# LoRA through p = x A^T and one extra pass per front slice, the front weight split once, and an x load moved to another queue

**Profiler page.** The page is one execution under the profiler, slowest core; times in us unless marked ns, Lnnn a source line. Parts: engine busy times, 40 slices in busy tenths (PEclk is TensorE's granted clock), DMA queues, the critical chain, the costliest instruction groups (busy, mean ns, idle before and its releaser), DMA issues.

```text
span 449.5 us, 6019 instructions
## 1 busy us (share of the span) xinstructions
PE 428.8 (95%) x1958; PEld 348.4 (78%) x1958; DVE 270.8 (60%) x376; ACT 240.0 (53%) x450; POOL 146.0 (32%) x308
## 2 busy tenths in 40 slices
PE   8999987999999996999999989999999999999992
PEld 7888865777887885788888778888778888878881
DVE  4866477897487863676154767515576723464555
ACT  5725333588894755455751645584264558233431
POOL 3390173020022002722005663101666200287324
PEclk9999999999999997999999999999999999999997
DMA  7763643377243302000002500000340000022002
GB/s 258 301 242 101 224 176 135 141 256 260 93 187 142 120 2 93 0 0 1 1 0 104 194 11 0 1 1 1 144 162 0 0 0 0 0 96 93 1 1 93
DMA packets 12876, 40.87 MB, mean 91 GB/s; under 512 B 1842, under 2 KB 1842, under 8 KB 11828
## 3 DMA queue, kind: packets, MB, share of 16 engines
q1 hardware_dynamic: 12420, 37.42, 23.0%
q10 hardware_dynamic: 432, 3.15, 1.7%
HBM read 34.79 MB, written 5.77 MB: 90 GB/s over the span
## 4 chain that ended last, share of the span: by engine, by line
issue 44%; PE 23%; POOL 16%; DVE 7%; DMA 4%; ACT 2%; SPq 1%; POOLq 1%; DVEq 0%; ACTq 0%
PE bank L1031 12%; PE bank L1044 9%; POOL root L473 4%; POOL raw L494 3%; DMA a_pool<-stage_l 2%; DVE bias L814 1%; POOL raw L500 1%; POOL var L471 1%; POOL var L476 1%; POOL corr L472 1%; POOL rstd L477 1%; DMA gb<-in_gb_rows 1%; PE bank L1177 1%; ACT h_h L537 1%; DVE work L854 1%
## 5 line engine op out<-in xcount | busy, mean ns | idle before, releaser
L1031 PE MATMUL bank<-stage_h,z_h 128*128 128x512 f32 x192 | 78.0, 406 | 3.8 <-DVE z_l L955 3.8
L1031 PE MATMUL bank<-stage_h,z_l 128*128 128x512 f32 x192 | 76.4, 398 | 0.0
L1031 PE MATMUL bank<-stage_l,z_h 128*128 128x512 f32 x192 | 76.0, 396 | 0.0
L713 ACT ACTIVATE bank<-work 128x512 f32<-128x512 f32 x64 | 38.3, 599 | 57.3 <-DVE work L949 28.8
L471 POOL TENSOR_TENSOR var<-sumsq,eps_sum 128x2 f32<-128x2 f32 (+1 forms) x33 | 7.8, 237 | 185.8 <-ACT bank L713 185.8
L949 DVE SCALAR_TENSOR_TENSOR work<-bank,rstd,bias 128x512 f32<-128x512 f32 x48 | 36.0, 750 | 47.1 <-PE bank L1031 46.5
L704 ACT ACTIVATE z_h<-bank 128x512 fp32r<-128x512 f32 x48 | 28.6, 596 | 49.2 <-PE bank L1177 49.2
L1031 PE MATMUL bank<-x_h,mb_h 128*128 128x512 f32 x128 | 50.5, 394 | 0.2
L1031 PE MATMUL bank<-x_h,mb_l 128*128 128x512 f32 x128 | 50.0, 391 | 0.0
L1031 PE MATMUL bank<-x_l,mb_h 128*128 128x512 f32 x128 | 49.8, 389 | 0.0
L1031 PEld LDWEIGHTS bank<-stage_h,z_h 128*128 128x128 f32 x192 | 36.7, 191 | 11.1 <-DVE z_l L955 4.5
(11 more groups left out here) (158 smaller groups left out, 936.5 us busy)
## 6 DMA issues: line engine op xcount, KB each, us to landing
raw<-in_ent SPq DMA_DIRECT2D x24, 512.0 KB, 3.7
work<-in_ent SPq DMA_DIRECT2D x8, 512.0 KB, 3.8
raw<-in_xr SPq DMA_DIRECT2D x4, 1024.0 KB, 5.7
out<-raw SPq DMA_DIRECT2D x16, 256.0 KB, 2.5
raw<-in_path SPq DMA_DIRECT2D x6, 512.0 KB, 3.1
amp<-in_xt ACTq DMA_DIRECT2D x3, 1024.0 KB, 4.9
fold<-in_ap SPq DMA_DIRECT2D x8, 256.0 KB, 6.0
amp<-in_wc SPq DMA_DIRECT2D x4, 256.0 KB, 5.6
```

The source lines that it names most:

```text
L713: nc.scalar.activation(bank[SQUARE_BANK][:, :], work[:, i, :], ACT.Square, accum_out=sumsq[:, n:n + 1]).then_inc(sq_done, 1)
L1031: last = nc.tensor.matmul(dst, a, b, start=n == 0, stop=n == len(passes) - 1)
```

**Timings so far.**

| what | value |
|---|---|
| time, median of 3 runs | 450.82 us (450.11 to 451.67) |
| the profiled execution's own time | 451.35 us |
| its span | 449.5 us |
| TensorE (PE) busy | 428.8 us, 95% |
| VectorE (DVE) busy | 270.8 us, 60% |
| ScalarE (ACT) busy | 240.0 us, 53% |
| GpSimd (POOL) busy | 146.0 us, 32% |
| mean granted clock of TensorE | 0.986 |
| matmuls of the rank product (L1082) | 32, 15.3 us busy, 477 ns each |
| last split of h of batch 0 starts | 153.3 us |
| x of batch 1: load issued | 168.1 us |

**Task.**

```python
# x is (4, 512, 512); one adapter of 8 per batch, rank 16
H = einsum('btd,od->bto', x, W)
xa = einsum('btd,brd->btr', x, A[adapter_idx])
delta = einsum('btr,bor->bto', xa, Bm[adapter_idx])
c = H + delta * scalings[adapter_idx][:, None, None]      # the LoRA layer

amp = sigmoid(c @ amp_w + amp_b)
ph = tanh(c @ ph_w + ph_b) * pi
h = (cos(ph) + sin(ph)) * amp
for l in range(2):
    e = h @ ent_w[l] + ent_b[l]
    ent = e @ ent_pw[l] + ent_pb[l]
    h = layer_norm(h + ent, ln3_g[l], ln3_b[l])
    t = einsum('bsd,pdf->pbsf', h, path_w[l]) + path_b[l][:, None, None, :]
    mod = cos(phase[l]) + sin(phase[l])
    interf = sum(t * mod[:, None, None, :], axis=0)
    h = layer_norm(h + interf, ln4_g[l], ln4_b[l])
out = x + h
```

**Change tried.**

- Per batch, eight passes of 512 columns over x_h and x_l give p, with a stack of four 16-row parts of A (three high, one low) as weights: p_product. ScalarE and VectorE split p into p_stack.
- Each front slice gets one more pass, q_stack times p_stack, in its own bank. The rank products, their sums onto the fold and the splits of the sums per batch go.
- The fold is split once, at ent steps 4 to 7 (front_high, front_low); x of batch 0 is split at steps 8 to 11. The scale goes into the split of q. A is loaded by adapter and split straight into a_stack, without a pool in HBM; q keeps its pool.
- gb lies in a part of fold, and is loaded when the fold has been split. x of batch 1 is loaded by SyncE once h of batch 0 is split; x of batches 2 and 3 is still loaded by ScalarE. The q stack of a batch is loaded when the slices of the one before are done.
- The loops over the batches are written out on ScalarE, VectorE, TensorE and GpSimd.

```diff
         bias = sb("bias", [P, STAGES, D])
-        gb = sb("gb", [P, 2, D])
-        a_stack = sb("a_stack", [P, D], F32R)
+        a_stack = sb("a_stack", [P, B * KT, 4, RANK], F32R)
+        p_stack = sb("p_stack", [P, T], F32R)
+        a_raw = sb("a_raw", [P, B, KT * RANK])
         q_stack = sb("q_stack", [P, 2 * D], F32R)
...
         tile = [work[:, 2, :], work[:, 3, :]]
-        b_raw, a_raw = work[:, 2, :], work[:, 3, :]
-        lsum = [raw[:, 2, 0:D], raw[:, 2, D:2 * D]]
-
-
-        turn = [mod[:, 0, :], mod[:, 1, :], lsum[0], lsum[1]]
+        b_raw = work[:, 2, :]
+        gb = fold[:, KT - 1, :].rearrange("p (a b) -> p a b", a=2)
+
+
+        turn = [mod[:, 0, :], mod[:, 1, :], raw[:, 2, 0:D], raw[:, 2, D:2 * D]]
         turn_first = [mod[:, 0, :], mod[:, 1, :], mod[:, 0, :], mod[:, 1, :]]
         gates = [amp[:, m, :] for m in range(KT)]
         res = raw[:, 0:2, :].rearrange("p a (b c) -> p (a b) c", b=2)
-        lsum_first = tile
         late_h, late_l = stage_h[:, STAGES - 1, :, :], stage_l[:, STAGES - 1, :, :]
...
-        LORA_STEP = {6: 1, 7: 2, 8: 3, 9: 4, 10: 5, 11: 6, 12: 7, 13: 8}
-        LORA_LAG = 3
+        FOLD_AT, X_FIRST = RING, 2 * RING
+        P_STEP = 11
         SLICE_STEP = {1: 0, 2: 1, 3: 2, 5: 3, 6: 4, 8: 5, 9: 6, 10: 7}
...
         LAG = 2
-        LORA_AT = 5
+        P_AT = 6
         SPREAD_AT = {3: 2, 4: 3}
...
             sp.dma_start(b_raw, bt).then_inc(b_in, 16)
-            sp.dma_start(a_raw, aa).then_inc(a_in, 16)
             adapter = []
             def load_stack(bb):
-                q_rows, a_rows = [rows[bass.ds(adapter[bb], 1)].rearrange("o h r c -> (o h r) c")
-                                  for rows in (q_pool, a_pool)]
-                sp.dma_start(q_stack[0:2 * RANK, :].bitcast(F32), q_rows).then_inc(stack_in, 16)
-                sp.dma_start(q_stack[2 * RANK:3 * RANK, :].bitcast(F32), q_rows[0:RANK]).then_inc(stack_in, 16)
-                sp.dma_start(a_stack[0:RANK, :].bitcast(F32), a_rows[0:RANK]).then_inc(stack_in, 16)
-                sp.dma_start(a_stack[RANK:3 * RANK, :].bitcast(F32), a_rows).then_inc(stack_in, 16)
+                rows = q_pool[bass.ds(adapter[bb], 1)].rearrange("o h r c -> (o h r) c")
+                sp.dma_start(q_stack[0:2 * RANK, :].bitcast(F32), rows).then_inc(stack_in, 16)
+                for j in (2, 3):
+                    sp.dma_start(q_stack[j * RANK:(j + 1) * RANK, :].bitcast(F32), rows[0:RANK]).then_inc(stack_in, 16)
             for g, (kind, l, k) in enumerate(STEPS):
...
                     sp.dma_start(q_pool[:, 1], q_l.bitcast(F32)).then_inc(pooled, 16)
-                    sp.wait_ge(a_split, 2)
-                    sp.dma_start(a_pool[:, 0], am_h.bitcast(F32)).then_inc(pooled, 16)
-                    sp.dma_start(a_pool[:, 1], am_l.bitcast(F32)).then_inc(pooled, 16)
                 if g == RING - 1:
                     sp.wait_ge(small_in, 32)
                     for bb in range(B):
                         adapter.append(sp.value_load(idx_i[0:1, bb:bb + 1], min_val=0, max_val=NADAPT - 1))
+                    for bb in range(B):
+                        sp.dma_start(a_raw[:, bb, :], aa[bass.ds(adapter[bb], 1)].rearrange(
+                            "o p c -> (o p) c")).then_inc(a_in, 16)
                 if g == 2 * RING:
                     sp.wait_ge(const_done, 5)
-                    sp.wait_ge(pooled, 64)
+                    sp.wait_ge(pooled, 32)
                     load_stack(0)
             def batch(b, with_next):
-                if with_next:
-
-                    sp.wait_ge(l_mm, b * NSLICE + NSLICE)
-                    load_stack(b + 1)
+                if b + 2 < B:
+
+                    sp.wait_ge(s_mm, (b + 2) * NSLICE)
+                    load_stack(b + 2)
                 for i in range(NT):
...
                     sp.dma_start(res, xr[b + 1]).then_inc(res_in, 16)
-            sp.dma_start(gb[:, :, :], gb_rows.partition_broadcast(P)).then_inc(gb_in, 16)
-
+            sp.wait_ge(llo, KT)
+            sp.dma_start(gb, gb_rows.partition_broadcast(P)).then_inc(gb_in, 16)
+            sp.wait_ge(s_mm, NSLICE)
+            load_stack(1)
             sp.wait_ge(acc_done, acc_value(L * FT))
             sp.dma_start(res, xr[0]).then_inc(res_in, 16)
+            sp.wait_ge(hlo, KT)
+            sp.dma_start(amp[:, :, :], xt[1]).then_inc(x_in, 16)
             for b in range(B):
...
                     act.wait_ge(step_done, (st // 2 + 1) * FT)
-                if u == 0:
-                    act.wait_ge(llo, ITEMS)
                 if u >= 2:
...
                 stage_high(st, k)
-            def lora_high(bb, c, place):
-
-                act.wait_ge(lsum_done, bb * ITEMS + c)
-                k, q = lora_tile(c)
-                nc.scalar.activation(mb_h[:, k, q], place[c % 2], ACT.Copy).then_inc(lhi, 1)
+            def front_high(m):
+
+                act.wait_ge(q_mm, 2)
+                act.wait_ge(m_dve, m + 1)
+                nc.scalar.activation(mb_h[:, m, :], fold[:, m, :], ACT.Copy).then_inc(lhi, 1)
+
+            def p_high(bb, source):
+                act.wait_ge(p_mm, bb + 1)
+                nc.scalar.activation(p_stack[0:4 * RANK, :], source[0:4 * RANK, :], ACT.Copy).then_inc(p_hi, 1)
             def x_high(bb, k):
...
                 act.wait_ge(q_mm, h + 1)
-                nc.scalar.activation(q_h[:, h * D:(h + 1) * D], bank[h][:, :], ACT.Copy).then_inc(q_hi, 1)
-
-            act.wait_ge(scaled_a, 1)
-            nc.scalar.activation(am_h[:, :], a_raw, ACT.Copy).then_inc(a_split, 1)
+                nc.scalar.activation(q_h[:, h * D:(h + 1) * D], bank[h][:, :], ACT.Copy,
+                                     scale=col[:, SCALE:SCALE + 1]).then_inc(q_hi, 1)
+            act.wait_ge(a_in, B * 16)
+            adapters = a_raw[:, :, :].rearrange("p b (k r) -> p (b k) r", r=RANK)
+            for j in range(3):
+                nc.scalar.activation(a_stack[:, :, j, :], adapters, ACT.Copy).then_inc(a_split, 1)
             for k in range(RING, FT):
                 ent_split(0, k)
-                if k < 2 * RING:
-                    x_high(0, k - RING)
-                if k - LORA_LAG in LORA_STEP:
-                    lora_high(0, LORA_STEP[k - LORA_LAG], lsum_first)
+                if FOLD_AT <= k < FOLD_AT + KT:
+                    front_high(k - FOLD_AT)
+                if X_FIRST <= k < X_FIRST + KT:
+                    x_high(0, k - X_FIRST)
             def first_gate(s, place):
...
                     ent_split(1, k)
-                if FT + k - LORA_LAG in LORA_STEP:
-                    lora_high(0, LORA_STEP[FT + k - LORA_LAG], lsum_first)
+                if k == 0:
+                    p_high(0, bank[0])
                 if k == 2:
...
                     act.wait_ge(stage_done, STAGES * KT)
-                if with_next:
+                if 0 < b < B - 1:
                     act.wait_ge(hlo, b * KT + KT)
-                    act.dma_start(amp[:, :, :], xt[bass.ds(b + 1, 1)].rearrange(
-                        "a p k t -> (a p) k t")).then_inc(x_in, 16)
+                    act.dma_start(amp[:, :, :], xt[b + 1]).then_inc(x_in, 16)
                 seq = order(with_next)
...
                     if with_next:
-                        if LORA_AT <= pos < LORA_AT + NSLICE:
-                            lora_high(b + 1, pos - LORA_AT + 1, lsum)
+                        if pos == P_AT + 1:
+                            p_high(b + 1, bank[LORA_BANK])
                         if pos in X_AT:
                             x_high(b + 1, pos - X_AT[0])
-            batch(0, True, first=True)
-            with act.Fori(1, B - 1) as b:
-                batch(b, True)
-            batch(B - 1, False)
+            for b in range(B):
+                batch(b, b < B - 1, first=b == 0)
         @block.vector
...
                                                ALU.subtract).then_inc(stage_done, 1)
-            def lora_sum(bb, c, place, source):
-
-                k, q = lora_tile(c)
-                if c > 2:
-                    dve.wait_ge(llo, bb * ITEMS + c - 2)
-                dve.wait_ge(l_mm, bb * NSLICE + c)
-                nc.vector.tensor_tensor(place[c % 2], source, fold[:, k, q], ALU.add).then_inc(lsum_done, 1)
-
-            def lora_low(bb, c, place):
-                k, q = lora_tile(c)
-                dve.wait_ge(lhi, bb * ITEMS + c)
-                nc.vector.tensor_tensor(mb_l[:, k, q], place[c % 2], mb_h[:, k, q].bitcast(F32),
+            def front_low(m):
+                dve.wait_ge(lhi, m + 1)
+                nc.vector.tensor_tensor(mb_l[:, m, :], fold[:, m, :], mb_h[:, m, :].bitcast(F32),
                                         ALU.subtract).then_inc(llo, 1)
+
+            def p_low(bb, source):
+                dve.wait_ge(p_hi, bb + 1)
+                low = slice(2 * RANK, 3 * RANK)
+                nc.vector.tensor_tensor(p_stack[low, :], source[low, :], p_stack[low, :].bitcast(F32),
```

(127 more changed lines are left out.)

**Forecast.** TensorE, busy 95% of the span, was taken to bound the kernel almost everywhere, so added matmuls are paid and only its waits pay back: 450.8 + 7.1 - 4.5 - 6.2 - 2.2 = 445.0 us, between 441.5 and 449.0.

**Outcome.** New time over old: 0.9846, so faster.

The changed kernel takes 443.72 us (median of 4 runs, 443.67 to 444.04), the kernel before, beside it, 450.6 us. The ratio is 0.9846, with a 95% interval of 0.9827 to 0.9865: 1.5% faster. The profiled execution spans 441.9 us against 449.5 us, and the mean granted clock is 0.993 against 0.986.

The account below looks back on a forecast made before the run.

Parts of the forecast that it names:

- three stretches in which TensorE waited: Waits expected to go: streaming of layer 0's weights (4.5 us), x load in batch 0 (6.2), LoRA stack (2.2).
- Added matmuls: LoRA part of every batch: 8 more matmuls at 0.22 us, 1.8 us per batch, 7.1 us added for four batches.
- The ring of layer 0's weights: While layer 0's weights stream with batch 0's LoRA sums: VectorE paces the split-weight ring; 4.5 us over about 25 us goes.
- The late load of x: Batch 0: ScalarE issues the next x late; 3.4 us idle plus about 2.8 us at half clock, all 6.2 us goes.
- The stack's waits: Batches 1 and 2: 2.2 us of waits for the LoRA stack go, its load having a whole batch of lead.

**Why the prediction was right, and what it mis-sized.**

The prediction was 445.0 us, between 441.5 and 449.0; 443.72 us were measured. Its frame was right: TensorE is the limit, added matmuls are paid in full, and three stretches in which TensorE waited pay them back and more. That the sum came within 1.3 us is luck in part: it priced two of the three waits too low and the third too high, and those misses offset each other.

**The main cause.** The kernel became 1.5% faster because three waits of TensorE went: for the rank sums while the weights of layer 0 stream, for a late load of x at the start of batch 0, and for the LoRA stack in batches 1 and 2. The span became 7.6 us shorter although 32 matmuls came in (7.4 us at 0.23 us each), so the waits were worth about 15 us. This is shown by the kernel before with these three waits alone taken away (all but 0.7 us of the first) and its LoRA untouched: 437.6 us, 13 us below the 450.4 us of before and 6.1 us below the changed kernel.

**Added matmuls, predicted 7.1 us: right.** Eight more per batch, 0.23 us apart, make 1.85 us, for four batches 7.4 us. Between batches 1 and 2, and 2 and 3, the changed kernel takes 75.70 us each time, the kernel with the old LoRA and without the three waits 73.93 and 73.92 us. The Trainium skill, page "TensorE: Matmul & The Clock Gate", section "Wait — 56ns, not 53.3ns?", has 215.7 ns between the starts of matmuls of 512 columns at full clock; here they start 227 to 233 ns apart, and the measurement decides.

**The ring of layer 0's weights, predicted -4.5 us: the direction held, the size and the cause did not.** This is the step that failed. The stretch up to batch 0 became 5.49 us shorter although it holds 8 more matmuls, so some 7.3 us of waiting went, of which 0.6 us lie at the start and are no more than executions of the same code differ by (up to 1.05 us). The prediction took the loss from the counts of matmuls in two windows of 4 us, 16 and 14 instead of 19, and carried it over 25 us. Those counts give 5.5 us, not 4.5 (four matmuls of 0.22 us in every 4 us). What was there is five waits at the rank products (steps of up to 4.14 us, of which TensorE's matmuls need 2.97), one of 0.69 us at 86 us and smaller ones after it. And it held that VectorE's work paces the steps. In the step read closely (sum to sum 4.13 us) VectorE was idle for 1.05 us: ScalarE rounded a sum before it took the next block, VectorE split that block before the next sum, and the step was this round trip. With the rounding by ScalarE and the low part by VectorE one step later, and not one instruction less, the kernel took 445.7 us instead of 450.65 us. Only then was VectorE busy all the time (3.96 of 4 us), and part of that was operations drawn out beside GpSimd. The change cut this round trip by leaving the sums out, which also took the work away; within the changed kernel the two were not told apart.

**The late load of x, predicted -6.2 us: mis-sized, mostly by a wait beneath it.** The load was said to cost 3.4 us of idle time and 2.8 us of slow matmuls. Both went, and were 5.9 us together (3.4 and 2.5), but 1.0 us came back as the wait for the row sum of a bias, which the slow matmuls had hidden, so the stretch gave 4.90 us. With the load alone moved, the kernel before took 446.8 us instead of 450.65; with the load alone put back, the changed kernel took 447.6 instead of 443.7 us.

**The stack's waits, predicted -2.2 us: right, slightly more.** Batches 1 and 2 are 0.22 and 0.62 us longer with 1.85 us of matmuls more each, so 2.9 us went. The wait was a matter of the queue's order: the stack's four loads stood behind the stores of the batch before and the 1 MB load of the residual (issued from 254.17 us, wanted at 259.7 us, the last landed at 260.9 us, 5 us after its issue). Issued a batch ahead, with nothing in front of them, they landed in 2.0 to 2.6 us.

**The loops**, left out of the sum, cost nothing that the runs show: written out alone they gave 450.63 us against 450.65 us.

**What to carry to other kernels.**

When a change adds work to the engine that limits and still gains, ask which waits it took away on its way; here all three could be had by order alone, for 437.6 us. Where two engines hold up a third and yet each has idle time in every step, look at the timeline for a loop that goes through both in every step, and move one operation one step later before any work is taken out. When a wait is priced, look for the next one behind it: what was hidden (here 1.0 us of 5.9) comes out.

**What the runs showed of the hardware.**

- The wait of 3.3 to 3.4 us in batch 0 did not always have the same price. In four of the five profiles that have it, TensorE's granted clock fell to half behind it (1.2 GHz, matmuls 0.43 us apart); in one, the kernel before with two weight blocks issued ahead of the first stack, it stayed at 1.00 (2.4 GHz, 0.23 us apart). In that same profile a wait of 2.81 us at 52 us was followed by the half clock, while waits of 1.0 to 1.85 us left it at 1.00 in every profile. How long it stayed low varied too: the two groups of transposes around the wait were 10.34 us apart in the profile of before and 10.41 us with the rank sums rounded a step later (6.8 us at half the clock), 9.25 us with the loops written out and 9.17 us in the changed kernel with the late load put back (3.4 us at half the clock), 9.01 us where the clock stayed up, and 5.44 us wherever the wait was gone. So the price of such a wait is 3.6 to 5.0 us here, not one number.
- An operation of VectorE with two inputs in SBUF can take over twice its time beside GpSimd. In the kernel before with the rank sums rounded a step later, the update of the bias row took 1.78 us where it takes 0.75 alone, while GpSimd was in a product of its own (timeline):

```profile
65.09 1.57 POOL L455 TENSOR_TENSOR path_t<-path_t 128x512 f32<-128x512 f32 x1
65.43 1.78 DVE L814 SCALAR_TENSOR_TENSOR bias<-raw,col,bias 128x512 f32<-128x512 f32 x1
66.77 2.40 POOL L453 TENSOR_SCALAR path_t<-work,col 128x512 f32<-128x512 f32 x1
```

  The Trainium skill, page "SBUF — State Buffer", section "SBUF: two separate sides", says that the two engines share a pair of ports, and that a VectorE operation with two inputs in SBUF and a GpSimd operation that reads SBUF each hold it for the whole instruction while the other is fully blocked. These rows agree in the main: VectorE's operation ends only 0.55 us after GpSimd's first one, and GpSimd's next one, started before VectorE had ended, took 2.40 us where the same operation takes 1.57 us elsewhere. The one that starts second waits: in the kernel before, the update of the bias row at 69.40 us, begun 0.11 us ahead of GpSimd's operation, took its 0.75 us, and GpSimd's took 2.07 us instead of 1.57.
- A load issued behind stores lands late. In the kernel before, SyncE issued four stores of the LoRA pool from 35.71 us on (1.5 MB in all; the last two, 256 KB each, took it 2.61 and 1.88 us to issue, the first two, 512 KB each, 0.78 and 0.61 us), and the weight block behind them, issued at 41.77 us, landed 8.7 us later. In the changed kernel, which has the first two stores alone, the block behind them took 7.4 us. The median of such blocks is 3.7 and 4.4 us. Why the smaller stores took longer to issue, no run shows.
